# Half-size groups for a sorted edge list, two fp32r parts in place of three bf16 parts, and one-hot rows read from PSUM

**Trace summary.** The page is one execution under the profiler, slowest core; times in us unless marked ns, Lnnn a source line. Parts: engine busy times, 40 slices in busy tenths (PEclk is TensorE's granted clock), DMA queues, the critical chain, the costliest instruction groups (busy, mean ns, idle before and its releaser), DMA issues. The chain is left out here.

```text
span 4280.9 us, 64999 instructions
## 1 busy us (share of the span) xinstructions
PE 3726.6 (87%) x19522; PEld 2469.6 (58%) x19523; DVE 2383.0 (56%) x4238; ACT 1804.6 (42%) x3558; POOL 1909.4 (45%) x1967
## 2 busy tenths in 40 slices
PE   7999929999817999979999999976979998899984
PEld 4666614444514777747777777753545775457762
DVE  6344415555453999968888888854222344224345
ACT  1110105555412555546666666631014663036631
POOL 1888875444312666649999999920000000000001
PEclk9999969999956999989999999988999999999997
DMA  3222222121312666685555555522101000000000
GB/s 91 53 48 49 51 43 59 35 59 33 119 32 73 205 197 198 195 173 160 160 158 158 160 160 157 158 96 97 38 1 49 25 19 1 20 19 20 25 1 24
DMA packets 332609, 365.63 MB, mean 85 GB/s; under 512 B 127765, under 2 KB 272273, under 8 KB 332218
## 3 DMA queue, kind: packets, MB, share of 16 engines
q0 software_dynamic: 60928, 168.30, 15.0%
q1 hardware_dynamic: 253606, 176.95, 14.6%
q10 hardware_dynamic: 17940, 18.58, 1.3%
HBM read 312.07 MB, written 51.28 MB: 85 GB/s over the span
## 5 line engine op out<-in xcount | busy, mean ns | idle before, releaser
L302 PE MATMUL psum<-other_hot,attr_parts 125*96 125x512 bf16 (+1 forms) x2880 | 523.9, 345 | 44.1 <-DVE other_hot L366 44.1
L1626 PEld LDWEIGHTS psum<-message,scaled 128*128 128x128 f32 x2112 | 401.5, 190 | 206.2 <-issue 169.8
L282 POOL DMA_INDIRECT records<-stage,index x320 | 440.0, 1375 | 180.1 <-issue 180.1
L1626 PE MATMUL psum<-message,scaled 128*128 128x256 f32 x2112 | 514.3, 380 | 0.0
L302 PEld LDWEIGHTS psum<-other_hot,attr_parts 125*96 125x96 bf16 x2880 | 341.1, 123 | 225.9 <-DVE attr_parts L360 31.8
L1589 POOL TENSOR_SCALAR mhot<-lane,rec_m 128x128 bf16<-128x128 f16 x352 | 465.3, 1322 | 12.3
L1658 ACT ACTIVATE scaled<-mhot,rec_m 128x128 f32<-128x128 bf16 x1408 | 445.3, 390 | 2.2 <-POOL mhot L1589 2.2
L1579 POOL DMA_INDIRECT xsrc<-xs_d,rec_m x352 | 365.8, 1039 | 101.6 <-issue 64.9
L1290 POOL DMA_INDIRECT source<-p_d,rec_h x352 | 334.0, 949 | 170.0 <-issue 79.3
L1624 PE MATMUL psum<-message,scaled 128*128 128x512 f32 x704 | 359.8, 592 | 0.0
L1647 ACT ACTIVATE left<-psum 128x512 f32<-128x512 f32 x352 | 210.1, 597 | 322.6 <-PE psum L1611 322.6
(11 more groups left out here) (289 smaller groups left out, 6467.5 us busy)
## 6 DMA issues: line engine op xcount, KB each, us to landing
stack<-stack_d SPq DMA_DIRECT2D x352, 128.0 KB, 3.7
stack_d<-parts SPq DMA_DIRECT2D x176, 128.0 KB, 2.0
features<-in_edge_attr SPq DMA_DIRECT2D x20, 750.0 KB
near_by<-by_target_d SPq DMA_DIRECT2D x20, 640.0 KB, 4.0
w<-in_L_gnn_W SPq DMA_DIRECT2D x24, 512.0 KB, 4.2
record<-records SPq DMA_DIRECT2D x88, 80.0 KB
rec_h<-records SPq DMA_DIRECT2D x88, 80.0 KB
rec_m<-records SPq DMA_DIRECT2D x88, 80.0 KB
```

What stands on the lines that cost most here:

```text
L282: nc.gpsimd.indirect_dma_start(k.records[:, :], bass.IndirectOffsetOnAxis(ap=index[b][:, f:f + 1], axis=0), stage[b][:, f, :], None).then_ ...
L302: mm = nc.tensor.matmul(ps_sums[:, c0:c0 + cw], parts[n.two][:, j, f], hot[f][:, c0:c0 + cw], start=n.fixed and n.g == 0 and f == 0 and j ...
L1626: last = nc.tensor.matmul(by_kind[:, 0:2 + m:1 + m], scaled[t][:, 1 + m], message[t][:, 4 + m:8:3 - m], start=False, stop=t == SUB - 1 and ...
```

**Timings so far.**

| what | value |
|---|---|
| median of 3 runs | 4280.23 us (4279.01 to 4285.22) |
| profiled execution | 4282.65 us, span 4280.9 us, granted clock 0.942 |
| busy | PE 3726.6 us (87%), DVE 2383.0 (56%), ACT 1804.6 (42%), POOL 1909.4 (45%) |
| first chunk of the first stage on PE / first scatter | 26.24 us / 87.96 us |
| last scatter / first matmul of the counting stage | 625.14 us / 647.31 us |
| PE matmuls of one chunk, first stage (L302, x144) | 26.16 us, next chunk 27.6 us later |
| DVE add of counts from PSUM, 128x1280 (L711) | 1488 ns each |
| PE turns one of 40 pairs of heads, its product and the next scores | 8.02 us a pair |

**Task.**

```python
edge_index = jnp.stack([src, dst])
# layer 0: edge features (96 wide) summed by dst, joined to x, then a three-layer MLP
agg = jax.ops.segment_sum(edge_attr_96, dst, num_segments=n_nodes)
# layer 1: edge_dst = src, edge_src = dst; pre = irrep_linear(x, ...), p0 and p1 are its parts
ip1 = jnp.einsum('eum,eum->eu', p1[edge_dst], p1[edge_src]) / 3.0
s0 = jnp.concatenate([p0[edge_dst], p0[edge_dst], ip1], axis=-1)
w = ssp(edge_attr @ W_f1) @ W_f2 * (ssp(s0 @ W_s1) @ W_s2)
out0 = w1 * x0e * sh0[:, None] + w4 * (jnp.einsum('eum,em->eu', x1e, sh1) / jnp.sqrt(3.0))
out1 = w2[:, :, None] * x0e[:, :, None] * sh1[:, None, :] + w3[:, :, None] * x1e * sh0[:, None, None]
out = jax.ops.segment_sum(merge_irreps(out0, out1), edge_dst, num_segments=n)
# layer 2: mean over neighbours; layer 3: two attention layers of 8 heads, with a softmax over
# the edges of a node (done with a table of edge counts, node by node)
agg = jax.ops.segment_sum(x[src], dst, num_segments=n)
p = jnp.exp(scores - m[tgt]); w = p / (s[tgt] + 1e-16)
agg = jax.ops.segment_sum(w[:, :, None] * v[srcidx], tgt, num_segments=n)
```

**Change tried.** A tile's edges are padded to parts of 256 records, and a group is any two parts in a row, so that there are 83 groups (166 parts) and a group's halves may belong to two tiles: the sums of a group go out in two adds. All records are blanked by one transfer at the start. In the first stage the features and the one-hot rows are fp32r, in two parts (two passes of TensorE); VectorE subtracts the high part from a copy of it in PSUM and makes 11 of 16 one-hot rows from node numbers in PSUM, ScalarE makes the other 5 in two steps, and the rows have 8 buffers in place of 16. The sort is done before the first features are used. The target rows of the hidden stage are fp32r in two passes too. The attention's transposes go in six loads over three banks, the sixth between the products. The diff, cut to its core:

```diff
-GROUPS = (EDGES + TILES * (GROUP - 1)) // GROUP
-GROUPS += -GROUPS % SLOTS
-FULL = -(-EDGES // GROUP)
+
+PART = GROUP // 2
+GROUPS = -(-((EDGES + TILES * (PART - 1)) // PART) // 2)
+HOTS = 8
+ACT_HOTS = tuple(range(2, CHUNK, 3))
+DVE_HOTS = tuple(f for f in range(CHUNK) if f not in ACT_HOTS)
...
+    whole = count // slots - 1
     for g in range(-ahead, peeled * slots):
         at(0, g)
-    with engine.Fori(peeled, count // slots - 1) as i:
+    with engine.Fori(peeled, whole) as i:
         for slot in range(slots):
             at(i, slot)
-    for g in range(count - slots, count + behind):
+    for g in range(whole * slots, count + behind):
         at(0, g)
...
+def in_tiles(rows):
+
+    return rows.rearrange("(h p t) c -> p h t c", p=P, t=SUB // 2)
...
-        parts = [sb(f"attr_parts{b}", [EP, 3, CHUNK, EA96], BF16) for b in range(2)]
+        parts = [sb(f"attr_parts{b}", [EP, 2, CHUNK, EA96], F32R) for b in range(2)]
         other_c = [sb(f"other_c{b}", [EP, CHUNK]) for b in range(2)]
-        rest = sb("attr_rest", [EP, CHUNK, EA96])
-        hot = [sb(f"other_hot{f}", [EP, COLS], BF16) for f in range(CHUNK)]
+        hot = [sb(f"other_hot{f}", [EP, COLS], F32R) for f in range(HOTS)]
+        apart = sb("apart", [EP, COLS], F16)
...
+        ps_node = k.psum[0:EP, 5:8].rearrange("p c n -> p (c n)")[:, 0:COLS]
+
+        thirds = [slice(i * BANK, (i + 1) * BANK) for i in range(3)]
+        ps_high = [k.psum[0:EP, i % 2] for i in range(3)]
...
-                def write_blanks():
-
-                    empty = blank[:].rearrange("p t c -> p (t c)")
-                    sp.wait_ge(blank_ready, 1)
-                    sp.dma_start(k.records[FULL * GROUP:, :].rearrange("(g p t) c -> p g (t c)", p=P, t=SUB),
-                                 empty[:, None, :].broadcast_to([P, GROUPS - FULL, SUB * REC])).then_inc(blanked, 16)
-                    sp.wait_ge(last_known, 1)
-                    for b in range(TILES):
-                        group = sp.value_load(last_group[0:1, b:b + 1], min_val=0, max_val=GROUPS - 1)
-
-                        sp.wait_ge(blanked, 16 * (b + 1))
-                        sp.dma_start(k.records[bass.ds(group * GROUP, GROUP), :].rearrange("(p t) c -> p (t c)", p=P),
-                                     empty).then_inc(blanked, 16)
...
-                    pool.wait_ge(blanked, 16 * (TILES + 1))
+                    pool.wait_ge(blanked, 16)
...
-                    pe.wait_ge(split_dve, 2 * n.g + 2)
+                    pe.wait_ge(split_dve, 3 * n.g + 3)
                     for f in range(CHUNK):
-                        pe.wait_ge(hot_ready, n.g * CHUNK + f + 1)
-                        for j in range(3):
+                        if f in ACT_HOTS:
+                            pe.wait_ge(act_hot_ready, n.g * len(ACT_HOTS) + ACT_HOTS.index(f) + 1)
+                        else:
+                            pe.wait_ge(hot_ready, n.g * len(DVE_HOTS) + DVE_HOTS.index(f) + 1)
+                        for j in range(2):
                             for c0, cw in CHUNKS:
-                                mm = nc.tensor.matmul(ps_sums[:, c0:c0 + cw], parts[n.two][:, j, f], hot[f][:, c0:c0 + cw],
+                                mm = nc.tensor.matmul(ps_sums[:, c0:c0 + cw], parts[n.two][:, j, f], hot[f % HOTS][:, c0:c0 + cw],
                                                       start=n.fixed and n.g == 0 and f == 0 and j == 0,
-                                                      stop=n.fixed and n.g == chunks - 1 and f == CHUNK - 1 and j == 2)
+                                                      stop=n.fixed and n.g == chunks - 1 and f == CHUNK - 1 and j == 1)
                         mm.then_inc(hot_used, 1)
 
-                over_chunks(pe, add_up, sum_totals)
+                sum_totals()
+                over_chunks(pe, add_up)
...
                     nc.scalar.activation(parts[n.two][:, 0], wide[n.slot][:], ACT.Copy).then_inc(split_act, 1)
-                    act.wait_ge(split_dve, 2 * n.g + 1)
-                    nc.scalar.activation(parts[n.two][:, 1], rest[:], ACT.Copy).then_inc(split_act, 1)
-
-                over_chunks(act, split)
+                    act.wait_ge(picked, n.g + 1)
+                    act.wait_ge(split_act, n.g + 1)
+                    high = parts[n.two][:, 0].rearrange("p f c -> p (f c)")
+                    for i, third in enumerate(thirds):
+                        if n.reaches(1) or i == 2:
+
+                            act.wait_ge(split_dve, 3 * n.g + (1 if i == 2 else i - 2 if i else 0))
+                        nc.scalar.activation(ps_high[i], high[:, third].bitcast(F32), ACT.Copy).then_inc(high_out, 1)
+
+
+                act.wait_ge(blank_ready, 1)
+                act.dma_start(k.records.rearrange("(g p t) c -> p g (t c)", p=P, t=SUB),
+                              blank[:].rearrange("p t c -> p (t c)")[:, None, :].broadcast_to([P, GROUPS, SUB * REC])
+                              ).then_inc(blanked, 16)
+                def hots(n):
+
+                    act.wait_ge(picked, n.g + 1)
+                    for i, f in enumerate(ACT_HOTS):
+                        e = n.g * len(ACT_HOTS) + i
+                        if n.reaches(1) or i >= 1:
+
+                            act.wait_ge(act_hot_ready, e)
+                        nc.scalar.activation(apart[:], k.node[0:EP, :], ACT.Abs, bias=other_c[n.two][:, f:f + 1],
+                                             scale=-1.0).then_inc(apart_ready, 1)
+                        if n.reaches(1) or f >= HOTS:
+
+                            act.wait_ge(hot_used, n.g * CHUNK + f - HOTS + 1)
+                        act.wait_ge(apart_ready, e + 1)
+                        nc.scalar.activation(hot[f % HOTS][:], apart[:], ACT.Relu, bias=k.ones[0:EP, 0:1], scale=-1.0
+                                             ).then_inc(act_hot_ready, 1)
+
+                def split_and_hots(n):
+                    split(n)
+                    hots(n)
+
+                act.wait_ge(masks_ready, 8)
+                nc.scalar.activation(ps_node, k.node[0:EP, :], ACT.Copy).then_inc(node_out, 1)
+                over_chunks(act, split_and_hots)
...
-                    dve.wait_ge(split_act, 2 * n.g + 1)
-                    if n.reaches(1):
-
-                        dve.wait_ge(split_dve, 2 * n.g)
-                    v.tensor_tensor(rest[:], wide[n.slot][:], part[:, 0], ALU.subtract).then_inc(split_dve, 1)
-                    dve.wait_ge(split_act, 2 * n.g + 2)
-                    v.tensor_tensor(part[:, 2], rest[:], part[:, 1], ALU.subtract).then_inc(split_dve, 1)
+                    low, whole = (t.rearrange("p f c -> p (f c)") for t in (part[:, 1], wide[n.slot][:]))
+                    for i, third in enumerate(thirds):
+                        dve.wait_ge(high_out, 3 * n.g + i + 1)
+                        v.tensor_tensor(low[:, third], whole[:, third], ps_high[i], ALU.subtract
+                                        ).then_inc(split_dve, 1)
+                    dve.wait_ge(node_out, 1)
                     dve.wait_ge(picked, n.g + 1)
-                    for f in range(CHUNK):
-                        if n.reaches(1):
-
-                            dve.wait_ge(hot_used, (n.g - 1) * CHUNK + f + 1)
-                        v.tensor_scalar(hot[f][:], k.node[0:EP, :], other[:, f:f + 1], None,
+                    for f in DVE_HOTS:
+                        if n.reaches(1) or f >= HOTS:
+
+                            dve.wait_ge(hot_used, n.g * CHUNK + f - HOTS + 1)
+                        v.tensor_scalar(hot[f % HOTS][:], ps_node, other[:, f:f + 1], None,
                                         ALU.is_equal).then_inc(hot_ready, 1)
...
-                use_features(Turn(0, 0, SLOTS, chunks))
...
-                use_features(Turn(0, 1, SLOTS, chunks))
-
                 dve.wait_ge(offsets_summed, 1)
-                st.done(v.tensor_scalar(cnt_i[:], ps_every, float(GROUP - 1), None, ALU.add))
-                st.settle()
-                st.done(v.tensor_scalar(grp_i[:], cnt_i[:], GROUP.bit_length() - 1, None, ALU.arith_shift_right))
...
+                def place_groups():
+                    st.done(v.tensor_scalar(group_tile[:], group_no[:], grp_start[:, 1:2], None, ALU.is_ge))
                     st.settle()
-                st.done(v.tensor_copy(k.group_tile[0:EP, :], group_tile[:]))
-                st.settle()
+                    for b in range(2, TILES):
+                        st.done(v.scalar_tensor_tensor(group_tile[:], group_no[:], grp_start[:, b:b + 1], group_tile[:],
+                                                       ALU.is_ge, ALU.add))
+                        st.settle()
...
-                    if n.reaches(2):
-                        use_features(n)
-
-                over_chunks(dve, fill)
+                    use_features(n)
+
+                over_chunks(dve, fill, place_groups)
...
                     def count(n):
                         pe.wait_ge(key_ready, n.g + 1)
```

(193 more changed lines are left out.)

62 lines of the change are left out of this document (34 added, 28 removed).

**Effect.** Faster: a run takes 6.0% less time than it did.

The changed kernel takes 4025.48 us (median; 4023.83 to 4027.47 us) against 4281.07 us of the kernel before in the same comparison (4279.01 to 4285.22 us): a ratio of 0.9402, 95% interval 0.9386 to 0.9418, or 255.6 us less. The prediction said 4060 us, 4005 to 4125 us.

A forecast was written before the change was run, and what follows sets the result against it. The prediction took GpSimd's scatter to bound the first stage, with TensorE near the same pace. Gains of 87 (first stage) + 52 (messages) + 46 (hidden) + 10 (counting) + 7 (node split) + 20 (attention) = 222 us gave 4058; predicted 4060 us, range 4005 to 4125.

The forecast's parts named there:

- The scatter sets the first stage: First stage: GpSimd's 320 indirect stores bound it, 537 us, 26.9 us a chunk; left alone, 24 us a chunk, 480 us.
- TensorE alone would hold the old pace too: First stage: TensorE takes 26 us a chunk, so it alone would hold the pace; the change takes both limits away.
- TensorE would need about 18 us a chunk with two passes: First stage: two fp32r passes in place of three bf16 ones leave TensorE about 18 us a chunk.
- VectorE would need about 19 us a chunk: First stage: 11 one-hot rows of 1.49 us and three subtractions take VectorE about 19 us a chunk.
- The scatter starts at 55 to 60 us: First stage: sorting before splitting starts the scatter earlier than 87.96 us, at 55 to 60; gain 30 of the stage's 87 us.
- The term for the 6.8 MB of blank records: Start of the first stage: the scatter waits for 6.8 MB of blanks, so it starts at 55 to 60 us.
- The message stage loses 52 us: Message stage: five groups fewer at 10.42 us each give 52 us; one more 0.69 us add fits VectorE's 84%.
- The hidden stage gives 46 us: Hidden stage: fewer groups, at 5.5 us in place of 5.7, give 46 us; TensorE would allow 5.3, VectorE is 92% busy.
- Counting gives 10 us: Counting stage: loses 10 us as five of 88 groups go.
- Attention gives 20 us: Attention: transposes stop waiting for ScalarE (39.8 us idle over 80 pairs of heads); late sixth copy delays exponentials, so half comes, 20 us.
- The split of the node values into two parts for three: Node split: loses 7 us.
- The strongest way to the other side: First stage: PSUM reads slow GpSimd, scatter 646 us; extra adds cost group stages 130 us; about 4300 us. Slower: 0.03.

**Why the prediction was right, and where its sizes were off.**

**The main cause.** The largest part of the 256 us is the first stage, 103 us. The stage goes through the edges in 20 chunks. There GpSimd's scatter (320 indirect stores that write the sorted edge records) is the longest chain; 42 us come because it starts earlier, 60 us because it runs faster. The 60 us are the stores' own time, 440 us before and 380 us after. By the trace of the kernel before, about 41 us of that were added to stores that met VectorE's one-hot rows, and about 20 us to the 16 stores that began during its first subtraction of a chunk, 1.76 us long with two SBUF inputs. The change makes the rows from PSUM and cuts the subtraction into three.

The faster run needs two things at once. VectorE's one-hot rows must not read their f16 tile in SBUF: with those reads put back alone, the mean store grew from 1187 to 1325 ns, the scatter from 477 to 521 us and the kernel by about 43 us, though each row got faster (955 ns against 1541 ns). And TensorE must have less than the stores' 24 us of work in a chunk: with a third pass put back alone, the stores stayed at 1187 ns, but GpSimd waited 77 us for indices and the kernel took 84 us more. TensorE's relief without the other (the kernel before with two of its three passes) left the time where it was, 4287 against 4285 us. That the three subtractions read PSUM matters little: with their high part read from SBUF the kernel took 4026.9 against 4025.5 us.

The earlier start is read from the traces; no run separates its parts. VectorE had the first indices ready at 44.7 us in place of 71.7 us, since it sorts before it works on the features. The first store began 1.1 us behind them, in place of 16 us: the blank records, which were written last before and are written at the start now, had landed. The rest of the 256 us is the groups (83 in place of 88), two passes for three in the hidden stage, and the attention's order.

The Trainium skill, *GPSIMD Engine Reference*, "1. Specifications", says that GpSimd's SBUF interfaces are shared with VectorE and that it contends with VectorE instructions in a 2-port perf mode or with two SBUF inputs; the Trainium skill, *VectorE: DVE Perf Modes*, "Why PSUM operands drop a tier", that an fp32 operand in PSUM keeps an instruction at 1x. The traces agree: stores that lay under the rows took 1.71 to 1.72 us before (f16 in SBUF to bf16), 1.45 to 1.77 us with the SBUF reads put back (f16 to fp32r), and 1.18 to 1.20 us under rows from PSUM. For two SBUF inputs they agree with a condition: a store that began 0.33 us into a subtraction of 1.76 us took 2.49 us, one that began 0.19 us before an equally long one took 1.19 us, and one that began during three of 0.69 us each took 1.34 us.

**Point by point.**

- *The scatter sets the first stage, at 26.9 us a chunk, and would run at 24 us when left alone: right.* 320 stores of 1.187 us with 0.30 us between them took 477 us; 480 was said.
- *TensorE alone would hold the old pace too, so both must fall: right in kind,* by the changed kernel with a third pass (scatter 549 us) and the kernel before with two (539 us). The third pass makes 28.1 us of TensorE work a chunk, more than the 26 us before, so how much of the 60 us short stores alone would have given stays open; by the chunk times (26.2 x 19 + 24 = 522 us in place of 537) an estimate is 15 us.
- *TensorE would need about 18 us a chunk with two passes: undersized.* It took 20.3 us, at a granted clock of 0.93 in that chunk. It cost nothing, as that is still under 24 us.
- *VectorE would need about 19 us a chunk: right.* Its eleven rows and three subtractions took 16.1 + 2.0 us, and it was busy 18.7 us in all.
- *The scatter starts at 55 to 60 us, held up by the blank records: wrong.* It started at 45.8 us. The term for the 6.8 MB of blank records was too large: they landed 39.6 us after their issue at 3.2 us, that is at 43 us. The sort was done at 40.5 us, and VectorE then waited 3.9 us for the first chunk's edge features to arrive before it could make the indices at 44.7 us, so the blanks held nothing up. The stage gained 103 us in place of 87.
- *The message stage loses 52 us by five groups of 10.42 us: right,* 49.8 us. With 88 groups and all else changed it took 933.7 us against 932.1 before, so the second add of each group cost TensorE little or nothing there.
- *The hidden stage gives 46 us by fewer groups at 5.5 us in place of 5.7 us: right in kind, undersized.* 57.9 us came. (The prediction's own rates give 88 x 5.7 - 83 x 5.5 = 45 us.) The steady part took 5.42 us a group, so the rate of 5.5 us was too high. With 88 groups the rest of the change gave 22.6 us (about 18 said); five groups were worth 35.3 us, 7.1 us each and not 5.7 us, in part because the added ones ran slower than the others. That VectorE would be the limit is not shown: in 200 us TensorE was busy 196.2 us and VectorE 194.8 us.
- *Counting gives 10 us: the sum is right (8.9) by luck, from two errors that cancel.* The step took about 2 us a group. Five groups were worth 23.4 us, and the rest of the change cost 14.5 us, which the prediction left out; the second add of each group is its likely cause, though no run takes it alone.
- *Attention gives 20 us, half of TensorE's 39.8 us of idle time, since a late sixth copy delays the exponentials: undersized, by the delay.* 30.3 us came by the traces and about 30 us by putting the old order back. The exponentials end later, 0.13 us before they are needed, but TensorE waited for them 4.5 us in all 80 pairs, against 2.1 us before. The other part that did not come is work: TensorE was busy 795.4 us in the attention, against 791.0 us.
- *The split of the node values into two parts for three, between counting and the hidden stage: 7 us said,* 5.2 us came from the last matmul of the one to the first of the other.
- *The strongest way to the other side, that PSUM reads also slow GpSimd, did not happen:* under 16.1 us of them in a chunk the stores took 1.18 to 1.20 us. Its price was also added up wrongly: 4300 us is 4058 + 109 + 130, and leaves out the 57 us of faster scatter that would not be gained either; with them it is 4354 us.

The sum was 222 us and the measured gain 256 us. Of the 34 us missing, 16 are the first stage's (12 by its start), 12 the hidden stage's and 10 the attention's, with 4 us the other way in the small terms.

Left open: why an empty group costs more in counting (4.7 us) than the 2 us that the prediction took for its matmuls, and why the added groups ran slower in the hidden stage, where the DMA engines were 97% busy beside them.

**What to carry to other kernels.**

Where GpSimd's issue of indirect transfers is the longest chain, look at the duration of one issue with and without VectorE at work beside it, and at which of the two began first; if it grows, a slower VectorE instruction that reads PSUM can make the whole faster. When two engines need nearly the same time in a stage (26.9 and 26 us here), relief for one alone can give nothing, as the two passes without the short stores did here, and the pair must be changed and tested together. Price a unit of tiling by running a few more of them: the rate that was taken from the busiest engine undercounted it in two of three stages. Then look whether the added ones run like the others.

**What the runs showed of the hardware that was not expected.**

- In the kernel before, whether a subtraction with two SBUF inputs lengthened a store went with which of the two began first. A store that began 0.33 us into one of 1.76 us grew by 1.30 us; one that began 0.19 us before another of 1.76 us did not grow. Three of 0.69 us in a row (2.05 us in all) lengthened a store by 0.15 us.
- A VectorE compare of 1280 elements took 554 to 579 ns from f16 in SBUF to bf16, 955 ns from f16 in SBUF to fp32r (890 ns where it stood alone), 1541 ns from f32 in PSUM. The middle one still slowed the stores, by 0.35 us in the mean.
- TensorE's fp32r passes over the one-hot rows cost 7% more than bf16 ones: with three passes each, a chunk's 144 matmuls took 28.1 us in fp32r and 26.2 us in bf16, both at the full granted clock (a weight load of 96 columns took 162 ns and 123 ns in the mean).
